# Causal mask on the distances, rounding by chunk, and the bias at the head of GpSimd's pass

### What is the reference?

```python
V = x @ wv.T + bv                              # x is the layer-normed input
pos = x @ w3d.T + b3d                          # 3 coordinates per token
dist = pairwise_l2(pos)
scores = where(above_the_diagonal, -inf, -dist * hd ** -0.5)
out = softmax(scores) @ V
x = x0 + out @ wo.T + bo
h = layernorm(x)
h = s0 * concat([h, -h]) @ (+-1 from k0);  h = relu(h) * 2     # 1024
h = s1 * h @ (+-1 from k1);                h = relu(h) * 2     # 1024
result = x + s2 * h @ (+-1 from k2)                            # 256
```

### What was edited?

The mask becomes an addition to the distances ahead of the exponential: 0 on and below the diagonal, 4096 above it, whose exponential is zero. The exponential now waits for the mask, and the rounding for the exponential. Both halves of the rounding work on the two chunks instead of four rows, and stand one place earlier in the orders of ScalarE and VectorE. GpSimd's pass runs the bias (`bias_x`, four additions that prepare the residual) first, then the mask, then `rstd1_of`; before, it was `rstd1_of`, mask, bias. The order of the start is as it was.

```diff
+FAR = 2.0 ** 12
...
             def mask(i):
                 for kt in KEY_ORDER:
-                    pool.wait_ge(exp_done, i * 2 + (2 if kt == 0 else 1))
-                    diagonal = probs[:, ROW[kt]:ROW[kt] + P]
-                    nc.gpsimd.tensor_tensor(diagonal, diagonal, causal[:, :], ALU.mult).then_inc(masked, 1)
+                    pool.wait_ge(dist_done, i * 2 + (2 if kt == 0 else 1))
+                    diagonal = dist[:, ROW[kt]:ROW[kt] + P]
+                    nc.gpsimd.tensor_tensor(diagonal, diagonal, causal[:, :], ALU.add).then_inc(masked, 1)
...
             def body(n, ahead):                       # GpSimd
+                bias_x(n + 1)
+                mask(n + 1)
                 if ahead:
                     rstd1_of(n + 2)
-                mask(n + 1)
-                bias_x(n + 1)
...
             def exponent(i, h):                       # ScalarE
-                act.wait_ge(dist_done, i * 2 + h + 1)
+                act.wait_ge(masked, i * NT + (NT if h else NT - 1))
...
             def probs_high(i):
-                for j, kt in enumerate(KEY_ORDER):
-                    act.wait_ge(masked, i * NT + j + 1)
+                for h, (a, b) in enumerate(CHUNKS):
+                    act.wait_ge(exp_done, i * 2 + h + 1)
...
-                    row = slice(ROW[kt], ROW[kt] + SEQ - kt * P)
-                    nc.scalar.activation(probs_hi[:, row], probs[:, row], ACT.Copy, scale=E_SCALE)\
+                    nc.scalar.activation(probs_hi[:, a:b], probs[:, a:b], ACT.Copy, scale=E_SCALE)\
...
                     exponent(n + 1, 1)                # ScalarE's pass
+                    probs_high(n + 1)
                 relu_hi(n, NF + 2)
-                if attention:
-                    probs_high(n + 1)
...
             def probs_low(i):                         # VectorE
-                for j, kt in enumerate(KEY_ORDER):
-                    dve.wait_ge(probs_hi_done, i * NT + j + 1)
-                    row = slice(ROW[kt], ROW[kt] + SEQ - kt * P)
-                    nc.vector.scalar_tensor_tensor(out=probs_lo[:, row], in0=probs[:, row], scalar=E_SCALE,
-                                                   in1=probs_hi[:, row], op0=ALU.mult, op1=ALU.subtract)\
+                for h, (a, b) in enumerate(CHUNKS):
+                    dve.wait_ge(probs_hi_done, i * 2 + h + 1)
+                    nc.vector.scalar_tensor_tensor(out=probs_lo[:, a:b], in0=probs[:, a:b], scalar=E_SCALE,
+                                                   in1=probs_hi[:, a:b], op0=ALU.mult, op1=ALU.subtract)\
...
                 relu_lo(n, NF + 1)                    # VectorE's pass
+                if attention:
+                    probs_low(n + 1)
                 relu_lo(n, NF + 2)
-                if attention:
-                    probs_low(n + 1)
```

More of the change, by code:

```diff
@@ L443, in _ @@
             nc.gpsimd.memset(neg_half[:, :], -0.5).then_inc(filled, 1)
-            nc.gpsimd.memset(causal[:, :], 1.0).then_inc(filled, 1)
+            nc.gpsimd.memset(causal[:, :], 0.0).then_inc(filled, 1)
             nc.gpsimd.memset(pick[:, :, :], 0.0).then_inc(filled, 1)
@@ L452, in _ @@
             pool.wait_ge(filled, 4)
-            nc.gpsimd.affine_select(out=causal[:, :], in_=causal[:, :], compare_op=ALU.is_ge, fill=0.0, base=0,
+            nc.gpsimd.affine_select(out=causal[:, :], in_=causal[:, :], compare_op=ALU.is_ge, fill=FAR, base=0,
                                     pattern=[[1, P]], channel_multiplier=-1).then_inc(consts_made, 1)
@@ L544, in exponent @@
             def exponent(i, h):
-                act.wait_ge(dist_done, i * 2 + h + 1)
+                act.wait_ge(masked, i * NT + (NT if h else NT - 1))
                 if h == 0 and not (isinstance(i, int) and i == 0):
-                    act.wait_ge(probs_done, i * NT)
+                    act.wait_ge(probs_done, i * 2)
                 a, b = CHUNKS[h]
@@ L551, in probs_high @@
             def probs_high(i):
-                for j, kt in enumerate(KEY_ORDER):
-                    act.wait_ge(masked, i * NT + j + 1)
-                    if j == 0 and not (isinstance(i, int) and i == 0):
+                for h, (a, b) in enumerate(CHUNKS):
+                    act.wait_ge(exp_done, i * 2 + h + 1)
+                    if h == 0 and not (isinstance(i, int) and i == 0):
                         act.wait_ge(attn_summed, i * NT)
-                    row = slice(ROW[kt], ROW[kt] + SEQ - kt * P)
-                    nc.scalar.activation(probs_hi[:, row], probs[:, row], ACT.Copy, scale=E_SCALE)\
+                    nc.scalar.activation(probs_hi[:, a:b], probs[:, a:b], ACT.Copy, scale=E_SCALE)\
                         .then_inc(probs_hi_done, 1)
@@ L1023, in body @@
                 relu_lo(n, NF + 1)
-                relu_lo(n, NF + 2)
                 if attention:
                     probs_low(n + 1)
+                relu_lo(n, NF + 2)
                 relu_lo(n, NF + 3)
@@ L1115, in attend @@
                 if qt == 0:
-                    pe.wait_ge(probs_done, i * NT + NT)
+                    pe.wait_ge(probs_done, i * 2 + 2)
                     pe.wait_ge(v_done, i * NT + NT)
```

### What did one profiled run look like?

How to read it: one execution, slowest core, us unless ns; L and a number is a source line. 1 busy time by engine, 2 the same in 40 slices (tenths; PEclk the granted TensorE clock), 3 DMA queues, 4 the chain that set the end, 5 groups by cost and what they waited for, 6 DMA issues and landing times.

```text
span 438.8 us, 7136 instructions
## 1 busy us (share of the span) xinstructions
PE 419.2 (96%) x2408; PEld 239.0 (54%) x2408; DVE 301.2 (69%) x706; ACT 200.7 (46%) x346; POOL 98.5 (22%) x120
## 2 busy tenths in 40 slices
PE   6686999999999999999999999999999999999997
PEld 3343644566445844576446844575446744574445
DVE  5779777876877587876977487866868486645212
ACT  2167269134852279134843278135943278114110
POOL 3658202510063003410072004400071004100000
PEclk9869899999999999999999999999999999999999
DMA  4701421212241031312241031223130040001001
GB/s 143 229 1 49 143 75 50 97 48 67 104 128 63 26 144 48 96 48 85 83 143 48 24 143 48 96 72 91 53 96 0 24 145 1 1 24 73 0 1 48
DMA packets 28256, 31.36 MB, mean 71 GB/s; under 512 B 9544, under 2 KB 24016, under 8 KB 28240
## 3 DMA queue, kind: packets, MB, share of 16 engines
q1 hardware_dynamic: 28080, 31.14, 22.0%
q10 hardware_dynamic: 160, 0.01, 0.0%
HBM read 22.68 MB, written 4.26 MB: 61 GB/s over the span
## 4 chain that ended last, share of the span: by engine, by line
PE 63%; ACT 14%; DVE 11%; issue 6%; DMA 5%; POOL 0%; DVEq 0%; SPq 0%; ACTq 0%
PE fbank L1151 36%; PE fbank L1175 12%; PE mbank L1124 7%; ACT square L536 5%; DVE probs_lo L795 5%; PE mbank L1092 4%; ACT dist L542 2%; ACT probs L549 2%; ACT L542 2%; DMA coords_wide<-coords_dram 2%; DMA coords_dram<-pos 2%; ACT r L571 2%; PE mbank L1135 2%; DVE xn L694 1%; DMA x_in<-L_attn_x_dram 1%
## 5 line engine op out<-in xcount | busy, mean ns | idle before, releaser
L1151 PE MATMUL fbank<-r,w 128*128 128x512 f16 x1024 | 224.6, 379 | 0.0
L1151 PEld LDWEIGHTS fbank<-r,w 128*128 128x128 f16 x1024 | 100.2, 98 | 117.9
L571 ACT ACTIVATE r<-fbank 128x512 f16<-128x512 f32 x128 | 76.1, 594 | 155.0 <-PE fbank L1151 155.0
L845 DVE SCALAR_TENSOR_TENSOR r<-fbank,r 128x512 f16<-128x512 f32 x128 | 87.7, 689 | 73.3 <-ACT r L571 73.3
L1175 PE MATMUL fbank<-w,r 128*128 128x256 f16 x512 | 59.2, 273 | 0.0
L1151 PE MATMUL fbank<-h_t,w 128*128 128x512 f16 x256 | 56.6, 379 | 0.0
L1175 PEld LDWEIGHTS fbank<-w,r 128*128 128x128 f16 x512 | 50.0, 98 | 6.1 <-DVE r L845 0.2
L402 POOL TENSOR_TENSOR norm<-ve,neg_half 128x4 f32<-128x4 f32 x8 | 8.1, 1011 | 189.9 <-DVE ve L675 189.9
L1151 PEld LDWEIGHTS fbank<-h_t,w 128*128 128x128 f16 x256 | 25.0, 98 | 28.6 <-DVE h_t L838 0.3
L536 ACT ACTIVATE square<-coords_wide,pos_neg 128x128 f32<-128x128 f32 (+3 forms) x56 | 36.5, 728 | 4.2 <-DMA coords_wide<-coords_dram 4.1
L1124 PE MATMUL mbank<-v,probs_hi 128*128 128x257 f16 x160 | 29.1, 284 | 6.4 <-DVE probs_lo L795 6.0
(11 more groups left out here) (128 smaller groups left out, 377.4 us busy)
## 6 DMA issues: line engine op xcount, KB each, us to landing
coords_wide<-coords_dram SPq DMA_DIRECT2D x7, 768.0 KB, 4.7
x_keep<-L_attn_x_dram SPq DMA_DIRECT2D x8, 512.0 KB, 3.8
x_cur<-x_new SPq DMA_DIRECT2D x8, 512.0 KB, 2.9
out_dram<-y SPq DMA_DIRECT2D x15, 256.0 KB, 2.2
x_in<-L_attn_x_dram SPq DMA_DIRECT2D x7, 512.0 KB, 4.0
x_t<-L_attn_x_turned_dram SPq DMA_DIRECT2D x6, 512.0 KB, 3.2
norm_wide<-norms_dram SPq DMA_DIRECT2D x6, 512.0 KB, 3.8
k_bits<-L_ffn_k_dram SPq DMA_DIRECT2D x1, 1024.0 KB, 9.6
```

The costliest lines, as they stand in the source:

```text
L571: nc.scalar.activation(r[:, 0, use % NF, :], fbank[use % FBANKS][:, :], ACT.Relu)\
L845: nc.vector.scalar_tensor_tensor(out=r[:, 1, use % NF, :], in0=fbank[use % FBANKS][:, :], scalar=0.0, in1=r[:, 0, use % NF, :], op0=ALU.ma ...
L1151: last = nc.tensor.matmul(fbank[use % FBANKS][:, :], weights[:, k, m * P:(m + 1) * P], source[:, part, k, :], start=(k == 0 and part == 0) ...
```

### How fast was the old version?

| | us |
|---|---|
| median of 3 runs | 437.9 (437.69 to 438.53) |
| the profiled execution | 440.71 |
| its span, first to last instruction | 438.8 |
| TensorE busy | 419.2 (96%) |
| VectorE busy | 301.2 (69%) |
| ScalarE busy | 200.7 (46%) |
| GpSimd busy | 98.5 (22%) |

### What did the forecast say?

TensorE, full of matmuls, was taken to set the pace. Passes -2.9 us, start's rounding +1.1, second normalization +0.6 in the start and +0.2 in the passes: -1.0 us, hence 436.9 us, between 435.2 and 439.0.

### What happened to the run time?

New time over old: 0.9964, so close to no change.

| | before | after |
|---|---|---|
| median, us (22 runs each, side by side) | 437.82 (436.0 to 439.53) | 436.13 (434.23 to 438.71) |
| ratio to before | | 0.9964 (95%: 0.995 to 0.9979) |
| the profiled execution, us | 440.71 | 436.11 |
| its span, us | 438.8 | 434.3 |
| first dense matmul of pass 0 to the end, us | 384.6 | 381.5 |

What follows compares the result with a forecast made beforehand.

Steps and rivals of the forecast that it cites:

- the end of the company: Middle pass: rounding no longer beside GpSimd's bias, about 1.7 us instead of 3.28, ending over a microsecond before TensorE asks.
- The gain of the passes: Seven passes: nearly all 2.9 us of TensorE's waits for VectorE's rounding of the last probabilities come back.
- The slack of the second normalization in the passes: Passes: the next batch's bias falls beside this normalization, whose slack limits the loss to 0.2 us in all.
- The start's rounding: Start: exponential waits for masks, rounding still beside the bias; its end moves from 41.6 to about 42.7 us, 1.1 us lost.
- The second normalization in the start: Start: on the chain, now beside the next batch's bias, slowed by about 0.6 us.
- The way to the other side: Moved bias delays second normalization and rounding past their slack, 0.4 us in each of six passes: 439.1 us.

### Why was the prediction right in sum, and wrong in its terms?

Predicted were 436.9 us, 1.0 us less than before; measured 436.13, 1.7 us less. The mechanism is the predicted one: TensorE is the pacer, its waits for the rounded probabilities vanish from all seven passes, and the start gives part of it back. From the first dense matmul to the end the kernel takes 381.5 us instead of 384.6; in the start, the stretch behind the attention that ends at the first dense matmul takes 1.6 us more. 3.1 minus 1.6 minus 0.1 (below) leaves 1.4 us, inside the measured interval of 0.9 to 2.2.

**What freed TensorE.** In a middle pass the rounding ended 24.60 us after the first dense matmul, and TensorE wanted it at 24.18. Now it ends at 22.54. Two parts of the change do this, and each is enough alone, but for a wait of 0.27 us in one pass. With only the bias moved to the head of GpSimd's pass, the rounding's four operations took 1.69 us instead of 3.28 and ended at 23.03; the passes took the same 381.5 us as with the whole change. With everything but that move, mask and rounding began earlier, in two operations, and ended at 23.10 beside the bias; the passes took 381.0 us. Of the 1.50 us by which it ended sooner than before, 0.35 were the earlier start and 1.15 the shorter rounding: two operations beside the bias took 2.13 us where four took 3.28. The prediction called the end of the company "more important"; the passes needed one of the two, and either would do.

**The gain of the passes, predicted 2.9 us, was mis-sized: 4.0 were freed.** The idle time that the trace put before the attention was 0.32 us, but a middle pass reached its attention 0.47 us sooner without it, and the first pass 1.14 us sooner where the idle time was 0.99: 6 x 0.47 + 1.14 = 4.0.

**The slack of the second normalization in the passes, predicted to hold to 0.2 us in all, did not hold.** Beside the bias that normalization takes 2.40 us instead of 1.37, a weight load of the transposes behind it waits 0.18 us for it, the transposes take 1.20 us instead of 1.04, and a pass loses 0.17 us, 1.0 us in six passes. With the bias put back behind the mask a middle pass took 48.39 us, with it at the head 48.56.

**The start's rounding, predicted 1.1 us later, came 0.1 later.** The exponential did wait for the mask (1.85 us of idle time), and the rounding began 1.1 us later, counted from `rstd1_of(1)`, the factor of batch 1's first normalization, as foreseen. What was missed is that two operations suffer less from the bias beside them than four: 2.67 us against 3.69. By rows again, in the new order, it took 3.50 us, and the attention came 0.5 us later.

**The second normalization in the start, predicted to lose 0.6 us, lost 1.6.** It took 3.01 us instead of 1.38 beside the bias of the first pass, each of its four instructions 0.81 instead of 0.41. The 0.6 was low even by the pair of rows it named: 1.38 us stretched as 684 to 1207 ns is 1.0 us more. Held back behind that normalization in the first pass alone, the bias cost it nothing: 1.38 us, and 4.44 us to the first dense matmul instead of 6.06. That settles the place of the start's loss; the mask's new place was not it.

So two terms that were too small by 1.0 and 0.8 us stood against one too large by 1.0 us and a gain too small by 1.1, and the sum hid it. The way to the other side that was named, the moved bias delaying the second normalization and costing 0.4 us in each of six passes, was real at 0.17.

The slowing itself is shown by pairs of rows: the same rounding in 3.28 and 1.69 us, the same normalization in 1.38 and 3.01. That it is a matter of which operations touch SBUF together is the reading of the Trainium skill, page "SBUF — State Buffer", section "Who interferes with whom": "A DVE instruction with two SBUF inputs contends with a GpSimd instruction that reads SBUF", and the one that came first keeps the shared port pair for its whole instruction. The traces agree: the rounding, with two inputs in SBUF, was slowed, and four instructions lost 1.6 us in a middle pass where two lost 0.6, and in the start 1.1. The same section of the Trainium skill lets `tensor_scalar` contend in some modes; the normalization, a `tensor_scalar`, took 3.01 us instead of 1.38, but no row shows its mode.

**What this means for the change.** The part that carried its own price was the bias at the head: beyond the 0.4 us of one wait it added nothing to the passes that the rest did not bring, and it cost 1.6 us in the start and 1.0 in the passes. Without it, the kernel took 0.9883 of the time before (0.9845 to 0.992), against 0.9964 with it. That is 3.5 to 6.8 us less than before, from six executions; the stretches account for 3.5.

Left open is the start's own spread. In the profiled execution after the change it is shorter than before by 1.4 us in spite of the loss named here, because everything up to `rstd1_of(1)` came 1.5 us earlier, and because the attention, from its first matmul to the second normalization's `rstd`, took 6.54 us instead of 8.15, which before lay in part at the lower clock (granted 0.50 from 44.0 to 46.3 us). Over the six profiles, one of each kernel, this stretch goes with the mask's place: 6.53 to 6.54 us in the changed kernel and the three made from it, with the mask ahead of the exponential, 8.15 us in the kernel before and 7.84 with only the bias moved, with the mask behind it. But the medians do not bear out that the change gains these 1.6 us as a rule: with them it would be worth 3.0 us, outside the measured 0.9 to 2.2. And in the profile after the change the lower clock stood from 32.72 us on, ahead of the mask's first operation at 33.41. Whether the mask's place has a part in it is not shown.

### What carries over to other kernels?

Before moving an operation of GpSimd out of the way of one on VectorE, look at what it will stand beside instead, above all in the start, where here it lay on the chain: here it left a place that other parts of the change had already made harmless, for one that was not. Where the two must run together, few large operations on VectorE lost less here than many small ones. A sum that comes out right is no proof of its terms: compare stretches between fixed operations, one for each term.

### What did the runs show of the hardware that was not expected?

- A wait in front of TensorE cost more than its idle row, by some 0.15 us: 0.32 us of idle time were 0.47 us of a middle pass, with a granted clock of 1.00 before and after, and 0.99 us were 1.14 us of the first pass.
- VectorE's slowing beside GpSimd went by the instruction: 1280 columns took 1.69 us alone and 3.28 us beside the bias in four operations, 1.56 us alone and 2.13 to 2.67 us beside it in two. One of 128 columns took 0.28 us alone and 0.81 slowed, one of 512 columns 0.68 and 1.21, one of 768 columns 0.96 and 1.54: 0.53 to 0.58 us lost, whatever the width. In a middle pass three of the four were slowed, or one of the two; in the start all of them, the first of the four by some 0.4 us.
- In the start TensorE's granted clock falls to its lower level at different times from profile to profile, in the two shown here behind a wait. Before, a stretch of the attention ran at it; after, it had passed before the attention began. Windows of both, before first (us, TensorE busy, weight loads, VectorE, ScalarE, GpSimd, granted clock, DMA share, GB/s):

```profile
40.00:45.00 5.00, 2.93 (x18) 2.08 (x19) 4.03 (x10) 1.16 (x2) 4.92 (x5) 0.84 0.55 182
45.00:50.00 5.00, 4.98 (x26) 2.69 (x23) 3.57 (x16) 0.00 (x0) 1.07 (x2) 0.82 0.45 152
```

```profile
30.00:35.00 5.00, 2.28 (x11) 1.65 (x12) 4.63 (x18) 2.10 (x3) 2.58 (x5) 0.58 0.00 0
40.00:45.00 5.00, 4.34 (x34) 3.16 (x35) 4.28 (x16) 1.29 (x2) 4.92 (x4) 1.00 0.61 200
```

  Before, TensorE had idled 3.08 us ahead of the attention; after, 4.32 us ahead of the values' matmuls, earlier in the start, and 1.43 us ahead of the attention. At the lower level (1.2 GHz, granted clock 0.50) twelve matmuls for the values took 2.74 us, at the higher (2.4 GHz, granted 1.00) 1.49 us.
